# The folded weights of an inverted residual, prepared in an earlier stage of the same kernel

## What was changed

A class ResidualConstants holds the finished constants in tiles that live through the whole kernel. Its loads, its GpSimd work and a spread through device memory are put into the first project_and_norm (the one of L1), ahead of that stage's own GpSimd work. The scales of w1 and w2 are computed with one channel (or three) per partition, stored as a row of 288 and one of 64 to device memory, and read back broadcast over 112 and 128 partitions. The residual stage loses its constant loads, its GpSimd block, the waits for constants and the two VectorE multiplies that made the diagonals (GpSimd makes them now).

```diff
-def project_and_norm(nc, D, hs, rows_in, rows_out, weights, params, tag):
+class ResidualConstants:
+
+    BLK = 4
+    SETS = 2
+    Q = 32
+    COLS1 = 3
...
+        self.row1 = nc.dram_tensor("b_row1", (HID,), F32, kind="Internal").ap()
+        self.row2 = nc.dram_tensor("b_row2", (HALF,), F32, kind="Internal").ap()
...
+        self.bn1 = sb("b_bn1", [P, 2, self.COLS1])
+        self.bn2 = sb("b_bn2", [P, 2, 1])
...
+    def load(self, sp, D):
+        for tile, name in ((self.bn1, "b_bn1"), (self.bn2, "b_bn2"), (self.bnh, "b_bn_hid"), (self.bnd, "b_bn_dep"),
+                           (self.wd, "b_wd"), (self.eye, "b_eye"), (self.bnr, "b_bn_rows"), (self.bno, "b_bn_out"),
+                           (self.w1, "b_w1_T"), (self.w2, "b_w2_T")):
+            sp.dma_start(tile[tuple(slice(None) for _ in tile.shape)], D[name]).then_inc(self.loaded, 16)
+
+    def spread(self, sp):
+        sp.wait_ge(self.steps, 7)
+        n1 = HID // self.COLS1
+        sp.dma_start(self.row1.rearrange("(p n) -> p n", n=self.COLS1), self.t1[0:n1, 2, :]).then_inc(self.rows_out, 16)
+        sp.dma_start(self.row2.rearrange("(p n) -> p n", n=1), self.t2[0:HALF, 2, :]).then_inc(self.rows_out, 16)
+        sp.wait_ge(self.rows_out, 32)
+        sp.dma_start(self.wide1[:, :], self.row1.unsqueeze(0).broadcast_to([HALF + C, HID])).then_inc(self.rows_in, 16)
+        sp.dma_start(self.wide2[:, :], self.row2.unsqueeze(0).broadcast_to([P, HALF])).then_inc(self.rows_in, 16)
+
+    def prepare(self, pool):
+        steps, made = self.steps, self.made
+
+        def scale_of(tmp, variance, gain, n):
+
+            pool.tensor_scalar(tmp[:, 0, :], variance, EPS, 0.0, ALU.add, ALU.add).then_inc(steps, 1)
+            pool.wait_ge(steps, n + 1)
+            pool.tensor_tensor(tmp[:, 1, :], tmp[:, 0, :], self.half_power[:, 0:tmp.shape[2]], ALU.pow).then_inc(steps, 1)
+            pool.wait_ge(steps, n + 2)
+            return pool.tensor_tensor(tmp[:, 2, :], tmp[:, 1, :], gain, ALU.mult).then_inc(steps, 1)
+
+        def bias_of(dst, bn, tmp, n):
+
+            pool.wait_ge(steps, n)
+            pool.tensor_tensor(tmp[:, 3, :], bn[:, 2, :], tmp[:, 2, :], ALU.mult).then_inc(steps, 1)
+            pool.wait_ge(steps, n + 1)
+            pool.tensor_tensor(dst, bn[:, 1, :], tmp[:, 3, :], ALU.subtract).then_inc(made, 1)
+        pool.memset(self.half_power[:, :], -0.5).then_inc(steps, 1)
+        pool.wait_ge(steps, 1)
+        pool.wait_ge(self.loaded, 160)
+        scale_of(self.t1, self.bn1[:, 1, :], self.bn1[:, 0, :], 1)
+        scale_of(self.t2, self.bn2[:, 1, :], self.bn2[:, 0, :], 4)
+        scale_of(self.th, self.bnh[:, 3, :], self.bnh[:, 0, :], 7)
+        bias_of(self.bias_h[:, :], self.bnh, self.th, 10)
+        scale_of(self.td, self.bnd[:, 3, :], self.bnd[:, 0, :], 11)
+        pool.wait_ge(steps, 14)
+        pool.tensor_tensor(self.wds[:, :, :], self.wd[:, :, :], self.td[:, 2, :].unsqueeze(2).broadcast_to([P, SETS_H, 9]),
+                           ALU.mult).then_inc(steps, 1)
+        bias_of(self.bias_d[:, :], self.bnd, self.td, 15)
+        for g in range(self.SETS):
+            pool.tensor_tensor(self.diag[:, g, :, :], self.eye[:, :].unsqueeze(1).broadcast_to([P, 9, self.Q]),
+                               self.wds[:, g, :].unsqueeze(2).broadcast_to([P, 9, self.Q]), ALU.mult).then_inc(made, 1)
+        scale_of(self.tr, self.bnr[:, 3, :], self.bnr[:, 0, :], 16)
+        bias_of(self.bias_r[:, :], self.bnr, self.tr, 19)
+        scale_of(self.to, self.bno[:, 3, :], self.bno[:, 0, :], 20)
+        bias_of(self.bias_o[:, :], self.bno, self.to, 23)
+        pool.wait_ge(self.rows_in, 32)
+        pool.tensor_tensor(self.w1s[:, :], self.w1[:, :], self.wide1[:, :], ALU.mult).then_inc(made, 1)
+        n2 = self.BLK * self.SETS + QUARTERS
+        pool.tensor_tensor(self.w2s[:, :, :], self.w2[:, :, :], self.wide2[:, :].unsqueeze(1).broadcast_to([P, n2, HALF]),
+                           ALU.mult).then_inc(made, 1)
+        pool.wait_ge(made, 8)
...
+def project_and_norm(nc, D, hs, rows_in, rows_out, weights, params, tag, residual=None):
 
 
 
@@ -810,6 +921,8 @@
         normed = sem("p_normed")
         valued = sem("valued")
         stored = sem("p_stored")
+        if residual:
+            residual.begin(nc, ctx, sem)
 
         with nc.Block() as block:
             @block.sync
@@ -817,6 +930,8 @@
                 sp.dma_start(w[:, :], D[weights]).then_inc(loaded, 16)
                 sp.dma_start(par[:, :], D[params]).then_inc(loaded, 16)
                 sp.dma_start(sumdif[:, :, :], D["sum_dif"]).then_inc(loaded, 16)
+                if residual:
+                    residual.load(sp, D)
 
                 for y in range(0, HH, UNIT):
 
@@ -824,6 +939,8 @@
                     for h in range(2):
                         sp.dma_start(hs[h * HALF:h * HALF + C, HH + y:HH + y + UNIT, :],
                                      rows_in[h * HH + y:h * HH + y + UNIT].rearrange("y c n -> c y n")).then_inc(r_in, 16)
+                if residual:
+                    residual.spread(sp)
                 for y in range(0, HH, UNIT):
                     sp.wait_ge(valued, y + UNIT)
                     for h in range(2):
@@ -833,6 +950,8 @@
 
             @block.gpsimd
             def _(pool):
+                if residual:
+                    residual.prepare(pool)
                 pool.memset(tmp[:, 5:6], -0.5).then_inc(cleared, 1)
 
                 pool.wait_ge(cleared, 1)
...
@@ -1021,15 +1109,9 @@
                     rows = rows_in[BLK * k:BLK * k + BLK].rearrange("(p h) c n -> h c p n", h=2)
                     for h in range(2):
                         sp.dma_start(xs[h * HALF:h * HALF + C, s, :, :], rows[h]).then_inc(x_in[s], 16)
-                sp.dma_start(w1[:, :], D["b_w1_T"]).then_inc(loaded, 16)
-                sp.dma_start(bn1[:, :, :], D["b_bn1"]).then_inc(loaded, 16)
                 sp.wait_ge(cleared, 2)
                 for k in range(2):
                     load_x(k)
-                for tile, name in ((bnh, "b_bn_hid"), (bnd, "b_bn_dep"), (wd, "b_wd"), (eye, "b_eye"), (bnr, "b_bn_rows"),
-                                   (w2, "b_w2_T"), (bn2, "b_bn2"), (bno, "b_bn_out")):
-                    ap = tile[tuple(slice(None) for _ in tile.shape)]
-                    sp.dma_start(ap, D[name]).then_inc(loaded, 16)
                 sp.wait_ge(cleared, 4)
                 for k in range(2, XRING):
                     load_x(k)
@@ -1043,46 +1125,6 @@
                         load_x(k + XRING)
                 for s in range(2):
                     sp.wait_ge(stored[s], 32 * (NBLK // 2))
-
-            @block.gpsimd
-            def _(pool):
-                pool.memset(half_power[:, :], -0.5).then_inc(steps, 1)
-
...
-                pool.wait_ge(steps, 1)
-                pool.wait_ge(loaded, 160)
-                scale_of(t1, bn1[:, 1, :], bn1[:, 0, :], 1, K)
-                pool.wait_ge(steps, 4)
-                pool.tensor_tensor(w1s[:, :], w1[:, :], t1[:, 2, :], ALU.mult).then_inc(w1_ready, 1)
-                scale_of(th, bnh[:, 3, :], bnh[:, 0, :], 4)
-                bias_of(bias_h[:, :], bnh, th, 7)
-                scale_of(td, bnd[:, 3, :], bnd[:, 0, :], 8)
-                pool.wait_ge(steps, 11)
-                pool.tensor_tensor(wds[:, :, :], wd[:, :, :], td[:, 2, :].unsqueeze(2).broadcast_to([P, SETS_H, 9]),
-                                   ALU.mult).then_inc(dep_scale, 1)
-                bias_of(bias_d[:, :], bnd, td, 11)
-                scale_of(tr, bnr[:, 3, :], bnr[:, 0, :], 12)
-                bias_of(bias_r[:, :], bnr, tr, 15)
-                scale_of(t2, bn2[:, 1, :], bn2[:, 0, :], 16)
-                pool.wait_ge(steps, 19)
-                pool.tensor_tensor(w2s[:, :, :], w2[:, :, :], t2[:, 2:3, :].broadcast_to([P, BLK * SETS + QUARTERS, HALF]),
-                                   ALU.mult).then_inc(w2_ready, 1)
-                scale_of(to, bno[:, 3, :], bno[:, 0, :], 19)
-                bias_of(bias_o[:, :], bno, to, 22)
 
             @block.tensor
             def _(pe):
@@ -1154,20 +1196,16 @@
                                                   w2s[:, BLK * SETS + q, :], h2_r[:, k % 2, 2 * p + h, :], start=False, stop=True,
                                                   skip_group_check=True)
                     mm.then_inc(reduced, 1)
-                pe.wait_ge(w1_ready, 1)
                 for k in range(2):
                     for n in range(EPB):
                         expand(k, n)
                 pe.wait_ge(pads, 6)
-                pe.wait_ge(diag_ready, SETS)
                 for k in range(NBLK):
                     more = k + 2 < NBLK
                     depthwise(k, 0)
                     if more:
                         expand(k + 2, 0)
                     if k:
-                        if k == 1:
-                            pe.wait_ge(w2_ready, 1)
                         reduce_main(k - 1, 0)
                         reduce_rest(k - 1, 0)
```

(93 more changed lines are left out.)

## What the kernel has to compute

```python
HID, OUP, EPS = 288, 48, 1e-05

def _bn(x, g, b, m, v):
    scale = (g * jax.lax.rsqrt(v + EPS)).reshape(1, -1, 1, 1)
    shift = (b - m * g * jax.lax.rsqrt(v + EPS)).reshape(1, -1, 1, 1)
    return x * scale + shift

# L3, w1 (288, 48), wd (288, 1, 3, 3), w2 (48, 288), a g, b, m, v for each of three norms:
#   h = relu(_bn(1x1 convolution of x with w1, g1, b1, m1, v1))
#   h = relu(_bn(depthwise 3x3 convolution of h with wd, gd, bd, md, vd))
#   out = x + _bn(1x1 convolution of h with w2, g2, b2, m2, v2)
```

## Where the time went without the edit

| what | us |
| --- | --- |
| time, median of 3 (2117.99 to 2121.75) | 2120.07 |
| profiled execution: its own time / its span | 2124.06 / 2122.2 |
| GpSimd busy over the span | 765.1 |
| residual stage: first instruction to the end of the span | 1564.23 to 2122.2 |
| TensorE idle before its first expansion in the residual stage | 105.7 |
| GpSimd power over 112x288 / 128x64 / 128x8 / 128x3 / 128x1 | 46.4 / 10.6 / 1.66 / 0.88 / 0.57 |
| GpSimd multiply that makes w1s / w2s | 0.79 / 1.82 |
| one small load, from issue to landing (128 KB sum_dif; 2 KB b_bn_out behind other loads) | 2.4; 3.8 |
| first projection: first product / last sign of it (first load of the next stage) | 840.46 / 917.55 |
| loads of old rows there, from issue to landing, median of 16 of 384 KB | 11.2 |
| stores of results there, the same, median of 16 of 384 KB | 5.2 |

### Profiler output for the unedited kernel

One profiled execution on the slowest core, in us unless ns is written; L12 is line 12 of the kernel. 1 busy time (PEld: TensorE's weight loads), 2 busy tenths in 40 slices (PEclk: granted clock), 3 DMA queues, 4 the chain that ended last, 5 costly groups with the idle time before them and its releaser, 6 DMA issues. The chain is left out here.

```text
span 2122.2 us, 43782 instructions
## 1 busy us (share of the span) xinstructions
PE 1832.6 (86%) x16306; PEld 1197.3 (56%) x16306; DVE 1387.2 (65%) x2552; ACT 1066.5 (50%) x1961; POOL 765.1 (36%) x581
## 2 busy tenths in 40 slices
PE   6979179999999998459999999998503999999999
PEld 5535157777777775137777777776101455555555
DVE  5539968888888886658888888888541333333334
ACT  1116147777777775737777777776611222222220
POOL 2010055666666653036666566564029000000000
PEclk9989689999999999769999999999756999999999
DMA  2769420000000000930000000000760011101100
GB/s 74 250 193 201 105 54 22 22 24 22 22 24 22 22 24 13 168 97 23 24 22 23 23 22 24 22 22 9 125 170 0 3 32 32 33 18 33 32 18 25
DMA packets 74138, 111.26 MB, mean 52 GB/s; under 512 B 11248, under 2 KB 30560, under 8 KB 74032
## 3 DMA queue, kind: packets, MB, share of 16 engines
q1 hardware_dynamic: 74032, 109.65, 20.7%
HBM read 71.87 MB, written 37.75 MB: 52 GB/s over the span
## 5 line engine op out<-in xcount | busy, mean ns | idle before, releaser
L668 PE MATMUL gates_l<-xh_l,w_hi_l 112*112 112x512 f32 x3072 | 819.7, 402 | 106.3 <-DVE keep_l L730 106.3
L668 PEld LDWEIGHTS gates_l<-xh_l,w_hi_l 112*112 112x112 f32 x3072 | 537.9, 175 | 304.8 <-issue 107.2
L644 POOL TENSOR_TENSOR xh_l<-xf_l,xh_l 48x512 fp32r<-48x512 f32 x256 | 359.9, 1406 | 281.8 <-ACT xh_l L687 281.3
L668 PE MATMUL gates_l<-xh_l,w_lo_l 112*112 112x512 f32 x1536 | 450.4, 402 | 0.0
L639 POOL TENSOR_TENSOR xh_l<-hs,xh_l 48x512 fp32r<-48x512 f32 x254 | 303.6, 1195 | 173.7 <-DVE hs L759 173.7
L668 PEld LDWEIGHTS gates_l<-xh_l,w_lo_l 112*112 112x112 f32 x1536 | 270.0, 176 | 98.0
L1132 PE MATMUL b_dw<-b_hid,b_diag 32*32 32x512 f32 x9120 | 312.4, 599 | 0.0
L699 ACT ACTIVATE gate_if_l<-gates_l 112x512 f32<-112x512 f32 x256 | 153.4, 599 | 246.0 <-PE gates_l L668 246.0
L739 DVE TENSOR_TENSOR keep_l<-gate_if_l,cell_l 48x512 f32<-48x512 f32 x256 | 175.5, 686 | 140.7 <-ACT gate_if_l L699 140.7
L1132 PEld LDWEIGHTS b_dw<-b_hid,b_diag 32*32 32x32 f32 x9120 | 186.4, 103 | 114.4 <-issue 46.9
L748 DVE TENSOR_TENSOR cell_l<-keep_l,add_l 48x256 f32<-48x256 f32 x512 | 196.8, 428 | 26.6
(11 more groups left out here) (148 smaller groups left out, 1288.3 us busy)
## 6 DMA issues: line engine op xcount, KB each, us to landing
xf_l<-rows SPq DMA_DIRECT2D x256, 96.0 KB, 2.0
hs<-rows SPq DMA_DIRECT2D x32, 384.0 KB, 10.6
rows<-hs SPq DMA_DIRECT2D x32, 384.0 KB, 5.1
xr<-in_x_rows SPq DMA_DIRECT2D x24, 256.0 KB, 2.7
xc<-in_x_cols SPq DMA_DIRECT2D x24, 256.0 KB, 3.0
mixed<-stage SPq DMA_DIRECT2D x24, 256.0 KB, 3.0
edged<-stage SPq DMA_DIRECT2D x24, 256.0 KB, 3.2
mixed_sb<-mixed SPq DMA_DIRECT2D x32, 192.0 KB, 7.3
```

The source lines that it names most:

```text
L644: pool.tensor_tensor(xh[far[d]:far[d] + C, d, s, 1, :, 1:W + 1], xf[far[d]:far[d] + C, s, :].rearrange("p (b w) -> p b w", b=B), xh[far[d] ...
L668: mm = nc.tensor.matmul(ps[d][m][0:K, :], weight[:, d, m, t, :], xh[0:K, d, s, part, :, t:t + W], start=(first and t == 0), stop=(last and ...
```

## Expected

The prediction took GpSimd to bound the kernel where the change acts. From 2120 us it took off 52 in the residual stage and added 11 in the first projection: 2079 us, range 2067 to 2087.

## Measured

New time over old: 0.9819, so faster.

The changed kernel takes 2082.1 us (median of 4, 2081.32 to 2085.72) against 2120.7 us of the kernel before on the same chip: a ratio of 0.9819, with an interval of 0.9802 to 0.9836. It is 1.8% faster, about 38.6 us.

What follows compares the result with a forecast made beforehand.

Steps and rivals of the forecast that it cites:

- The term of 51 to 53 us in the residual stage: Residual stage: finished constants let VectorE's first keep start at about 1577.3 instead of 1629.72, giving back 51 to 53 us.
- the allowance for the clock: Residual stage: depthwise start at about 1587, perhaps 1 to 2 us later with a TensorE clock still low.
- The term of 9 to 12 us in the first projection: First projection: GpSimd's norm constants wait behind row stores and broadcasts; ScalarE starts near 898, stage ends 9 to 12 us later.
- The path to a slower kernel, small transfers that cost over 60 us in the projection,: First projection: small stores and broadcasts queued with results cost over 60 us instead of 11, giving 2130 us; slower 0.02.
- The path by which the small transfers overtake the loads, 2068 us,: First projection: small transfers overtake the loads, the projection loses nothing and the time is 2068; no chance of its own given.

## Looking back

### Why the prediction was right, and where its terms were off

**The main cause of the gain.** The kernel before took a power on GpSimd over 112x288, 46.4 us, at the opening of the residual stage while TensorE had no weights; the change takes it over 128x3, in 0.89 us. With the small powers alone, left in the residual stage, the kernel took 2081.75 us, 41 us less than the kernel before that was run beside it (2122.93); the fully changed one took 2082.1, 38.6 less than the kernel before beside it. With only the move to the first projection, powers as wide as before, it took 2108.37 us, 14.6 us less. So the size of the power is what made the kernel faster. On top of the small powers the earlier place gained nothing net as the change has it: it saved 10.9 us in the residual stage (35.5 to 24.5 us before the first depthwise product) and cost about as much in the projection (91.3 us against 80.4 before). It gains about 11 us more once the projection's own constants no longer wait for it: with these made first the kernel took 2070.6 us.

**The term of 51 to 53 us in the residual stage.** The step was: VectorE's first keep starts when its pads are done, about 12.5 us into the stage, and the depthwise products follow 9.4 us later, or 1 to 2 us after that with a low clock. The keep came after 12.4 us, as said. From there to the products it took 12.2 us, so the stretch gave 50.6 us: the allowance for the clock was a little small. The granted clock was at its lower level, 1.2 GHz, when the expansions began at 1579.1 and stayed there until about 1593.6, and a group of four products took 1.7 to 2.1 us instead of about 1.0. In the kernel before, it rose about 6 us after the first expansion (1627.5 to 1633.6). The windows of the profile after (us, PE busy, granted clock, DMA share, GB/s) show it:

```profile
1582.00:1585.00 3.00, 1.50 (x5) 0.50 0.67 161
1585.00:1589.00 4.00, 4.00 (x24) 0.50 0.82 174
1589.00:1592.00 3.00, 3.00 (x16) 0.50 0.00 0
1592.00:1594.00 2.00, 2.00 (x8) 0.59 0.00 0
1594.00:1598.00 4.00, 3.91 (x96) 1.00 0.00 0
```

The same from the profile before, with the busy times of all engines between the length and the clock:

```profile
1631.00:1633.00 2.00, 2.00 (x8) 0.87 (x6) 1.51 (x3) 0.69 (x1) 1.84 (x5) 0.50 0.00 0
1633.00:1634.00 1.00, 1.00 (x5) 0.13 (x2) 0.75 (x1) 0.69 (x1) 0.84 (x3) 0.71 0.00 0
```

After the change TensorE had done eight products and then stood idle for 1.5 us, waiting for VectorE, before it went on at 1584.4:

```profile
1584.36 2.08 PE L1146 MATMUL b_ex<-b_xs,b_w1s 48*128 48x512 f32 x4 [1.50 <-DVE b_hid L1276]
```

All four kernels that come to this stage with finished constants (the changed one, the one with the norm's constants first, the one with the wide powers moved and the one with ScalarE's queue) have this pause, and their clock rose 14.5 us or more after the first expansion. The two without it, the kernel before and the one with the small powers left in the residual stage, had the higher clock after 6.1 and 4.5 us. What the pause cost by itself was not tried.

**The term of 9 to 12 us in the first projection.** The step was: the row stores are issued after the last loads and land behind them, the broadcasts follow, and GpSimd's order holds the norm behind both, so that ScalarE starts some 61 us into the stage. ScalarE started 60.95 us into it and the stage was 10.9 us longer. That it came out to a tenth is luck, as two executions of this stage without any of the change took 80.4 and 77.3 us. GpSimd's order is shown: with the norm's constants made ahead of the wait and everything else as it was, the stage took 79.1 us instead of 91.3 and the kernel 2070.6. The late issue is shown too: with the row stores issued by ScalarE 14.0 us into the stage instead of 34.3, they landed in time, the stage took 76.8 us and the kernel 2066.82. That it mattered that all stood in one queue is not shown: on ScalarE's queue the first store landed at 856.3 us, with SyncE's last row load issued before it (856.1). One part of the step was put together wrongly, though the sum came out: the stores were said to land about 2 us after the loads. The last loads landed between 882 and 883.4 us, the store of 96 packets of 12 bytes with them at 883.1, and the one of 64 packets of 4 bytes at 887.2. The second landed 4.9 us behind the first in the residual stage too, with hardly a load under way, so that wait goes with the small store and not with the loads.

**The path to a slower kernel, small transfers that cost over 60 us in the projection,** did not occur: from the issue of the first store to the landing of the last broadcast it was 22 us. The longest first projection was that of the kernel with the wide powers moved, 114.3 us, 34 more than before, by GpSimd's powers and not by transfers; even that ended 0.7% faster than the kernel before.

**The path by which the small transfers overtake the loads, 2068 us,** did not occur either: the first store landed with the last loads. The kernels that came to this time had the spread off the norm's path (2070.6 and 2066.82 us).

**What was not in the sum.** From the first depthwise product to the end the changed kernel took 483.8 us, the kernel before 482.3. Both have a dip of the granted clock 20 to 40 us into this stretch, to 0.89 and 0.94 in two windows of 10 us before, to 0.76 and 0.90 after. The four variants that were run show a dip between 10 and 40 us into it and took 483.6 to 485.4 us. Ten us times what each such window lacks of the full clock is an estimate of the dip's cost: 1.7 us before, 3.4 after, and 3.4 to 5.1 in the variants. Less this estimate, the stretch takes 480.1 to 480.6 us in all six. So the 1.5 us goes with the dip; why its depth differs stays open.

**The total.** 2079 us was forecast and 2082.1 measured. By the terms: -52 was -50.6, +11 was +10.9, 1.5 us came on top, and the kernel before measured 0.7 us more than the 2120 of the sum.

### What to carry to other kernels

A scale that is needed along the columns of a tile should not be computed on every partition, where the operation is as dear as a power: compute it once with the channel on the partition, and spread it. Here that alone was worth 41 us. Where such work is moved to an earlier stage, look at what that engine owes that stage: put the wait for a slow transfer behind the stage's own work in the engine's program, and not ahead of it. A small transfer that something waits for should be issued before the megabytes and not after them: here 1 KB landed no sooner than the 384 KB issued just before it, on the same queue or on another.

### What the runs showed of the hardware that was not expected

- GpSimd's power goes by the columns: 0.57 us for 1, 0.88 for 3, 1.66 for 8, 10.6 for 64 and 46.4 for 288, that is about 0.16 us a column with 112 or 128 partitions, while a multiply over the same 112x288 took 0.79 us. The Trainium skill, page GPSIMD Engine Reference, section Performance versus the Vector engine, gives about 2.6 cycles per element for a two-input elementwise operation. At the 1.2 GHz of that section's own example this is an estimate of 2.2 ns a column; the multiply took 2.7 ns (0.79 us / 288, its fixed cost included), so the trace is near it, somewhat above. The power over the same tile took 59 times as long as the multiply.
- A store of 64 packets of 4 bytes landed 4 to 5 us after one of 96 packets of 12 bytes that was issued 0.4 to 0.5 us before it, in all four kernels with finished scales on single partitions: 17.8 against 14.1 us from issue to landing in the changed kernel, behind the loads of rows, 16.0 against 12.5 there with the norm's constants made first, 6.4 against 1.9 with the spread left in the residual stage, where the queue was nearly empty, 10.8 against 6.9 on ScalarE's queue. Why was not tried.
- A second queue did not let a small store past the loads of the first. On SyncE's queue the store of 1.1 KB landed at 883.1 us, the last row loads issued before it by 883.4; on ScalarE's queue it landed at 856.3 us, SyncE's row load issued 0.5 us before it at 856.1.
